# Moving layers 2 and 3 of the third batch tile behind the last Gram in a DLRM tower

**Profiler page.** The page is one execution under the profiler, slowest core; times in us unless marked ns, Lnnn a source line. Parts: engine busy times, 40 slices in busy tenths (PEclk is TensorE's granted clock), DMA queues, the critical chain, the costliest instruction groups (busy, mean ns, idle before and its releaser), DMA issues.

```text
span 114.4 us, 2491 instructions
## 1 busy us (share of the span) xinstructions
PE 104.3 (91%) x706; PEld 91.0 (80%) x706; DVE 83.5 (73%) x226; ACT 87.4 (76%) x209; POOL 71.1 (62%) x77
## 2 busy tenths in 40 slices
PE   5999999999999989779599989979999899996692
PEld 5967787787877766779599989869998799985690
DVE  5299979999998991389999664783874971959411
ACT  5399999999999996098965699962998943978031
POOL 2777777678777777777767777776777771000000
PEclk9999999999999999999999999999999999999999
DMA  4894563827254367941211211121121121000000
GB/s 52 249 247 117 159 210 86 228 53 224 84 190 154 121 185 188 353 139 60 60 47 47 75 47 47 56 63 51 48 73 50 46 66 32 0 0 0 0 0 1
DMA packets 6131, 11.17 MB, mean 98 GB/s; under 512 B 2308, under 2 KB 3589, under 8 KB 6118
## 3 DMA queue, kind: packets, MB, share of 16 engines
q1 hardware_dynamic: 3830, 6.35, 18.9%
q0 software_dynamic: 2272, 4.66, 14.7%
q10 hardware_dynamic: 16, 0.02, 0.1%
HBM read 11.01 MB, written 0.00 MB: 96 GB/s over the span
## 4 chain that ended last, share of the span: by engine, by line
PE 36%; ACT 33%; DVE 21%; issue 8%; ACTq 0%; DVEq 0%
DVE z L278 12%; PE ps_g L471 11%; ACT distance L672 10%; PE ps_m L491 7%; ACT onehot L677 7%; ACT hi L657 6%; ACT z L278 5%; PE ps_m L511 5%; DVE z L573 3%; PE ps_m L413 3%; PE ps_t L450 3%; PE ps_t L390 3%; DVE onehot L602 2%; PE ps_m L484 2%; ACT xt L712 1%
## 5 line engine op out<-in xcount | busy, mean ns | idle before, releaser
L278 DVE COPY z<-ps_g 32x56 f32<-32x56 f32 x128 | 33.0, 258 | 12.6 <-PE ps_g L471 11.0
L278 ACT COPY z<-ps_g 32x56 f32<-32x56 f32 x128 | 33.2, 260 | 11.4 <-PE ps_g L471 9.9
L361 POOL DMA_INDIRECT rows<-streamed_table_dram,row_numbers x32 | 32.9, 1028 | 9.8 <-issue 9.8
L379 POOL DMA_INDIRECT rows<-streamed_table_dram,row_numbers x31 | 29.3, 944 | 9.4 <-issue 9.4
L471 PE MATMUL ps_g<-xt 128*128 128x112 f32 x256 | 31.4, 276 | 2.0 <-DVE z L278 1.2
L471 PEld LDWEIGHTS ps_g<-xt 128*128 128x128 f32 x256 | 29.8, 192 | 3.0 <-issue 2.8
L602 DVE TENSOR_TENSOR onehot<-ps_g,codes_sb 125x1024 fp32r<-125x1024 f32 (+1 forms) x16 | 23.0, 1476 | 2.1 <-PE ps_g L395 2.1
L413 PE MATMUL ps_m<-onehot,hi 125*128 125x512 f32 x64 | 18.6, 418 | 0.6 <-DVE onehot L602 0.3
L672 ACT ACTIVATE distance<-ps_g,codes_sb 125x512 f32<-125x512 f32 x24 | 14.8, 697 | 2.2 <-PE ps_g L395 1.8
L413 PE MATMUL ps_m<-onehot,lo 125*128 125x512 f32 x64 | 15.9, 391 | 0.0
L413 PEld LDWEIGHTS ps_m<-onehot,hi 125*128 125x128 f32 x64 | 10.8, 188 | 6.1 <-DVE onehot L602 2.0
(11 more groups left out here) (39 smaller groups left out, 79.6 us busy)
## 6 DMA issues: line engine op xcount, KB each, us to landing
table<-tbl_dram SPq DMA_DIRECT2D x8, 448.0 KB
rows<-streamed_table_dram SPq DMA_DIRECT2D x128, 0.5 KB
rows<-streamed_table_dram,row_numbers POOLq DMA_INDIRECT x63, 2.5
w1p_sb<-w_pairs_dram SPq DMA_DIRECT2D x1, 768.0 KB, 6.6
w_sb<-w_dram SPq DMA_DIRECT2D x1, 512.0 KB
table<-tbl_dram SPq DMA_DIRECT2D x8, 52.0 KB
rows<-r_dense_x_dram SPq DMA_DIRECT2D x1, 256.0 KB, 5.9
w1d_sb<-w_dense_dram SPq DMA_DIRECT2D x1, 256.0 KB
```

Of the source, the lines that this page charges most:

```text
L278: last = copy(dst, src)
L361: pool.indirect_dma_start(out=rows[:, t, f, :], out_offset=None, in_=streamed_table, in_offset=bass.IndirectOffsetOnAxis(ap=row_numbers[:, ...
L379: pool.indirect_dma_start(out=rows[:, t, FIRST_STREAMED + at, :], out_offset=None, in_=streamed_table, in_offset=bass.IndirectOffsetOnAxis ...
```

**Old kernel.**

| | before |
|---|---|
| median of 3 runs | 116.38 us (116.11 to 118.25) |
| the profiled execution's own time | 116.26 us |
| its span in the profile | 114.4 us |
| TensorE (PE) busy | 104.3 us, 91% |
| VectorE (DVE) busy | 83.5 us, 73% |
| ScalarE (ACT) busy | 87.4 us, 76% |
| GpSimd (POOL) busy | 71.1 us, 62% |
| granted TensorE clock | 1.0 |
| last turn's transposes (turn 19) start | 98.78 us |
| "pairs" of the last tile start | 106.78 us |

**Computes.**

```python
e = stack([tbl_f[ids[:, f]] for f in range(26)], axis=1)          # [512, 26, 128]
combined = concatenate([e, r_dense_x[:, None, :]], axis=1)        # [512, 27, 128]
z = einsum('bfd,bgd->bfg', combined, combined)[:, triu_i, triu_j] # [512, 351]
h = concatenate([z, r_dense_x], axis=1)                           # [512, 479]
h = maximum(h @ W_top1 + b_top1, 0.0)                             # [512, 512]
h = maximum(h @ W_top2 + b_top2, 0.0)                             # [512, 256]
y = h @ W_top3                                                    # [512, 1]
```

**Modification.** In ORDER, layer 2 and layer 3 of the third tile (number 2) leave their places behind Gram 13 and Gram 14. Layer 2 of that tile now stands behind the dense part of the last tile, and its layer 3 between layer 2 and layer 3 of the last tile. Their sums go to the two banks of ps_g that Gram 14 used, so TensorE waits until that Gram is emptied. The last tile's h2 gets a buffer of its own, and the dense part of the last tile waits only for the second tile's layers. The output row of the third tile is copied to y by ScalarE in place of VectorE.

```diff
+LAST = TILES - 1
...
-         ("gram", 13), ("layer 2", 2), ("turn", 19), ("gram", 14), ("layer 3", 2), ("gram", 15), ("dense", 3),
-         ("pairs", 3), ("layer 2", 3), ("layer 3", 3))
+         ("gram", 13), ("turn", 19), ("gram", 14), ("gram", 15), ("dense", 3), ("layer 2", 2),
+         ("pairs", 3), ("layer 2", 3), ("layer 3", 2), ("layer 3", 3))
...
-        h2 = sb("h2", [P, N2, P])
+        h2 = sb("h2", [P, 2, N2, P])
...
-        def l2_block(m):
-            return ps_m[:, m, 2 * P:3 * P]
-
-        l3_row = ps_m[0:1, 0, BANK - P:BANK]
+        def l2_block(t, m):
+
+            return ps_g[:, 0, m, 2 * P:3 * P] if t == LAST - 1 else ps_m[:, m, 2 * P:3 * P]
+
+        def l3_row(t):
+
+            return (ps_g if t == LAST - 1 else ps_m[:, None])[0:1, 0, 0, BANK - P:BANK]
...
-            sp.wait_ge(y_dve, TILES)
+            sp.wait_ge(y_dve, TILES - 1)
+            sp.wait_ge(y_act, 1)
             sp.dma_start(out, y[:]).then_inc(y_stored, 16)
...
-                    last = pe.matmul(l3_row, w3_sb[:, m:m + 1], h2[:, m, :],
+                    last = pe.matmul(l3_row(t), w3_sb[:, m:m + 1], h2[:, t // LAST, m, :],
...
-                    pe.wait_ge(h2_act, t * N2)
-                    pe.wait_ge(y_dve, t)
+                    pe.wait_ge(h2_act, min(t, LAST - 1) * N2)
+                    pe.wait_ge(y_dve, min(t, LAST - 1))
...
+                if t == LAST - 1:
+                    pe.wait_ge(z_dve, TILES * UNITS - 1)
+                    pe.wait_ge(z_act, TILES * UNITS - 1)
                 pe.wait_ge(h1_dve, (t + 1) * 2)
...
-                elif step == "layer 3":
+                elif step == "layer 3" and i != LAST - 1:
                     move_y(i)
...
+                elif step == "layer 3" and i == LAST - 1:
+                    act.wait_ge(l3_done, LAST)
+                    act.copy(y_of(i), l3_of(i)).then_inc(y_act, 1)
```

More of the change, by code:

```diff
@@ L232, in build @@
         y_dve = sem("y_dve")
+        y_act = sem("y_act")
         y_stored = sem("y_stored")
@@ L293, in l1_finished, with y_of, l3_of @@
             return t * N1 + (n + 1 if t == TILES - 1 else 2 + n % 2 * 2)
-        def l2_block(m):
-            return ps_m[:, m, 2 * P:3 * P]
-        l3_row = ps_m[0:1, 0, BANK - P:BANK]
+        def l2_block(t, m):
+            return ps_g[:, 0, m, 2 * P:3 * P] if t == LAST - 1 else ps_m[:, m, 2 * P:3 * P]
+        def l3_row(t):
+            return (ps_g if t == LAST - 1 else ps_m[:, None])[0:1, 0, 0, BANK - P:BANK]
+        def y_of(t):
+            return y[0:1, t * P:(t + 1) * P].rearrange("p (g q) -> p q g", q=GROUP)
+        def l3_of(t):
+            return l3_row(t).rearrange("p (q g) -> p q g", q=GROUP)
         block = ctx.enter_context(nc.Block())
@@ L389, in warm_up @@
                 for _ in range(products):
-                    pe.matmul(ps_t[:, 0, 0:P], h2[:, 0, :], h2[:, 1, :], start=True, stop=True)
+                    pe.matmul(ps_t[:, 0, 0:P], h2[:, 0, 0, :], h2[:, 0, 1, :], start=True, stop=True)
             def spread_ids(i):
@@ L510, in layer_2 @@
                             pe.wait_ge(h1_act, t * 2 + n // 2 + 1)
-                        last = pe.matmul(l2_block(m), w2_sb[:, n, m * P:(m + 1) * P],
+                        last = pe.matmul(l2_block(t, m), w2_sb[:, n, m * P:(m + 1) * P],
                                          h1[:, n, :], start=(n == 0), stop=(n == L2_ORDER[-1]))
@@ L582, in move_y @@
                 dve.wait_ge(l3_done, t + 1)
-                dve.tensor_copy(y[0:1, t * P:(t + 1) * P].rearrange("p (g q) -> p q g", q=GROUP),
-                                l3_row.rearrange("p (q g) -> p q g", q=GROUP)).then_inc(y_dve, 1)
-            dve.memset(h2[:], 0.0).then_inc(h2_zeroed, 1)
+                dve.tensor_copy(y_of(t), l3_of(t)).then_inc(y_dve, 1)
+            dve.memset(h2[:, 0], 0.0).then_inc(h2_zeroed, 1)
             dve.memset(hot_ids_r[:].bitcast(F32), 0.0).then_inc(hot_ids_zeroed, 1)
@@ L661, in _ @@
             act.wait_ge(h2_zeroed, 1)
-            act.activation(h1[:, 0, 0:1], h2[:, 0, 0:1], ACT.Abs)
+            act.activation(h1[:, 0, 0:1], h2[:, 0, 0, 0:1], ACT.Abs)
             act.wait_ge(codes_landed, 16)
@@ L703, in layer_2_out @@
                     act.wait_ge(l2_done, t * N2 + m + 1)
-                    act.activation(h2[:, m, :], l2_block(m), ACT.Relu, bias=b2_sb[:, m:m + 1]).then_inc(h2_act, 1)
+                    act.activation(h2[:, t // LAST, m, :], l2_block(t, m), ACT.Relu, bias=b2_sb[:, m:m + 1]).then_inc(h2_act, 1)
             def copy_twice(half):
```

**Forecast.** The prediction took TensorE and the two emptying engines to bound the kernel in turns near the end. From 116.38 us, 1.1 us off for earlier pairs and 0.25 us added for layer 3 gave about 115.5 us, between 114.9 and 116.3.

**After the run.** The kernel now needs 1.0% less time.

| | before | after |
|---|---|---|
| median of 5 runs each | 116.27 us | 115.07 us (114.98 to 115.20) |
| ratio to before, 95% interval | 1 | 0.990 (0.9885 to 0.9916) |
| the profiled execution's own time | 116.26 us | 115.07 us |
| its span | 114.4 us | 113.1 us |
| Gram 13's emptying starts | 97.29 us | 97.18 us |

The kernel is 1.20 us faster by the two medians, 1.0% with an interval of 0.84 to 1.15%. Two before runs were added after the prediction, so its median reads 116.27 here and 116.38 ahead of it. One of its five runs, at 118.25 us, is in a slower state of the chip; without it the median is 116.20 us and the gain 1.13 us.

A forecast was written before the change was run, and what follows sets the result against it.

The forecast's parts named there:

- Gram 14's emptying starts 1.15 us earlier: Between Gram 13 and Gram 14: VectorE goes from copies and fold straight to Gram 14, at about 100.15 instead of 101.30 us.
- follow Gram 13 at once: On TensorE, with layer 2 gone: turn 19 and Gram 14 come directly after Gram 13, Gram 14 done about 99.5 us.
- The pairs start 1.1 us earlier: Last tile, after the last fold: the pairs start near 105.65 us instead of 106.78.
- a fold that waits for ScalarE: After Gram 14: ScalarE's emptying ends near 102.5 us and holds the fold back by perhaps 0.1 us.
- Layer 2 fits into TensorE's gap: Behind the dense products, ending near 103.4 us: 16 passes take 1.9 us, to 105.3, ahead of the last fold.
- Layer 3 in the tail costs 0.25 us: Before the last layer 3: four passes (0.53 us) in a gap that was 0.44 us cost about 0.25 us.
- ScalarE's row copy would be free: In the tail: ScalarE's copy of the third tile's row runs beside layer 3 and costs nothing.
- The first term: Stretch up to the pairs: they start about 1.1 us earlier, entering the sum as -1.1 us.
- the second: Tail: layer 3 of the third tile enters the sum as +0.25 us.
- The route to a slower kernel: ScalarE's queue slips, layer 2 waits for the bank and ends a microsecond behind the last fold; time near 117.0 us.

**Why the prediction was right, and which terms were off.**

**The main cause.** The kernel before ran layer 2 of the third tile on TensorE between Gram 13 and Gram 14 (1.80 us on the chain of waits), at a moment when VectorE and ScalarE emptied Gram 13 and then stood waiting for Gram 14 (VectorE 1.18 us). The change puts the layer into a gap in which TensorE waited for the last fold. Shown by: with layer 2 put back alone, and eight unused products of its size in its new place to keep TensorE busy, the kernel took 116.35 us, level with 116.22 for the kernel before on that chip (ratio 1.000, 0.997 to 1.003) and 1.28 us above the changed kernel's 115.07; the pairs of the last tile started 9.51 us after Gram 13's emptying, against 8.21 changed and 9.49 before. Layer 2 moves with its two ReLUs on ScalarE, and how the gain divides between TensorE's 1.80 us and ScalarE's 0.52 us is not shown.

**Gram 14's emptying starts 1.15 us earlier: held.** The prediction reckoned that VectorE would go straight from Gram 13's copies and fold into Gram 14's. Counted from Gram 13's emptying the start moved from 4.01 to 2.86 us, 1.15 us. The gain is less than the 1.80 us of the layer because the emptying engines became the limit: 2.29 us of copies and the fold have to end first. Turn 19 did not follow Gram 13 at once, as forecast, but waited 0.32 us for its rows; Gram 14 was done at about 99.7 us all the same, ahead of VectorE at 100.04.

**The pairs start 1.1 us earlier: right mechanism, term too small.** It was 1.28 us. The prediction took 0.1 us off for a fold that waits for ScalarE; that wait is there (VectorE's copies end at 102.11, the fold starts at 102.25, behind ScalarE's copies). It overlooked that the emptying itself would shrink, from 2.26 to 2.07 us. Before, both engines were released by Gram 14 in the same moment; now ScalarE comes 0.12 us later, from its xt copy. Giving ScalarE another order of z's partitions in the kernel before made the simultaneous emptying take 2.06 us and the kernel 0.7% faster (0.5 to 0.9%), so the slowness comes from the order and not from the Gram. VectorE's row copy, which left the stretch, brought little: the fold had started 0.25 us behind the end of Gram 14's copies and now started 0.14 us behind it, waiting for ScalarE. From the fold to the pairs it took 3.14 us instead of 2.97, and no run here shows why; so the way from the end of Gram 14's emptying to the pairs did not shorten (3.22 to 3.28 us).

**Layer 2 fits into TensorE's gap: held.** The forecast had its 16 passes take 1.9 us, read from a part of the timeline that shows 16 weight loads of a Gram (1.86 us) and not layer 2. The passes ran from 102.99 for 1.95 us, and TensorE still idled 0.45 us. With layers 2 and 3 of that tile left out altogether the pairs started 8.18 us after Gram 13's emptying instead of 8.21. What the prediction did not see is what an empty gap can cost: with layer 2 put back and the gap left empty TensorE idled 2.82 us, the granted clock was 0.50 in the 2.6 us behind it, and three of four executions took 117.9 to 118.0 us, the fourth 116.38. With eight unused products in the gap nine of ten took 116.3 to 116.6 us, but on another chip, on which the kernel before took that long less often too (two of 13 executions against five of 14), so that the filler did it is likely and not shown.

**Layer 3 in the tail costs 0.25 us: half of it.** The stretch from the pairs to the last row copy grew by 0.13 us, and was back at 5.66 us when that layer was left out. The forecast took 0.53 us for its four passes, which is what they took, less what is left of a gap of 0.44 us when the first half of the last tile's row runs in it too. It did not reckon that the last tile's own passes would get cheaper: before, its last two had to start anew behind ScalarE's ReLU and took 0.39 us, and now all four run on behind those of the third tile in 0.45 us. From the end of layer 2 to the row copy it took 1.01 us instead of 0.87. That ScalarE's row copy would be free held: it ran at 110.74 us, ahead of VectorE's at 111.18.

**The sum.** Forecast -1.1 + 0.25 = -0.85 us; measured -1.20 by the medians, -1.13 without the one long run of the kernel before (traces: -0.11 ahead of the changed stretch, -1.28, +0.13). The first term was too small by 0.18 and the second too large by 0.12, both to the same side. The forecast also counted from 116.38 us, the median of three runs of which one was long, and the other four of the five lie around 116.20; that is 0.18 of the 0.46 us between 115.53 and 115.07. Together they put 115.07 us near the lower end of 114.9 to 116.3. The route to a slower kernel, ScalarE's queue slipping so that layer 2 waits for its bank, did not occur: the bank was empty at 102.2 us, and TensorE was busy with Gram 15 and the dense products until about 103.1.

**What to carry to other kernels.**

Look for work on a busy engine that stands between two producers of a stage whose consumers wait, and for a later gap in which that engine itself waits; moving the one into the other is worth the producers' delay only until the consumers become the limit (here 1.15 of 1.80 us). Before taking work out of a gap of TensorE ahead of a critical stretch, look at the granted clock behind it and at the times of several executions: here a gap of 2.82 us had half the clock behind it, and with one of 2.21 us six of ten executions were 1.5 us longer. Unused products in the gap cost nothing here (the pairs started 8.15 us after Gram 13's emptying with them, 8.18 without). When two engines share a job and are released by the same semaphore, try different partition orders for them; it was worth 0.7% here.

**What the runs showed of the hardware that was not expected.**

**Two engines that copy in step into the same 32 partitions.** VectorE and ScalarE read different halves of the PSUM partitions (0 to 63 and 64 to 127) and write different columns of z. Started together in the same order of z's partitions, eight copies took 2.25 to 2.31 us on each; started 0.1 us or more apart 2.05 to 2.08; started together in orders that never meet in the same 32 partitions 2.06 to 2.08, at all Grams from 60 us on. This one edit made the kernel before 0.7% faster (0.5 to 0.9%). Being in the same 32 partitions is not enough by itself: 0.12 us apart, with copies of 0.25 us, the two were there together for about half of the time and lost nothing. The order also changes which source columns are read at one time, so whether the reads or the writes collide is not shown. The Trainium skill, page "SBUF — State Buffer", section "Who interferes with whom", says that PE and ACT never wait on anyone; here ScalarE lost about 0.2 us in each such emptying, and the measurement decides. The Trainium skill, page "PSUM — Partial Sum Buffer", section "PSUM bank collisions raise a hardware error", says that accesses of two engines to different quadrants of one bank run clean. Both orders of this kernel keep the engines in different quadrants, and one of them was slower by 0.2 us.

**The clock behind a gap.** After 2.82 us without work TensorE ran 12 passes in 2.93 us at a granted clock of 0.50 (1.2 GHz of 2.4), and layer 2 of the last tile, from 111.1 us on, had 1.00 again. The same passes took 1.60 us at 1.00 in the traces with a gap of 2.21, 1.55, 1.03 or 0.45 us. By their times, six of the ten executions with the gap of 2.21 us were about 1.5 us longer than the other four, at a mean granted clock of 0.985, and none of four was once the gap was filled, on another chip. The kernel before, with its gap of 1.55 us, had the same mean clock of 0.985 in seven of 27 executions (117.65 to 118.78 us), without a trace that shows where; the changed kernel, with 0.45 us, in none of five. The Trainium skill, page "TensorE: Matmul & The Clock Gate", section "What's actually happening", has the array throttled by default and released by activity, at the same two levels; the trace agrees, with 0.50 on the first products behind the gap and 1.00 from 111.1 us on.
